# Halves kept apart in chunked attention, FFN rows rounded whole, and filler products left out

## The chip, the cores and the metric

The kernel runs on one core of a Trainium2 chip. The metric is the device time of one execution in microseconds. A core has five engines with a queue each: TensorE (PE in the profile, PEld its weight loads), VectorE (DVE), ScalarE (ACT), GpSimd (POOL) and SyncE (SP, which issues the DMAs). Each engine takes its instructions strictly in the written order; semaphores are all that orders one engine against another.

## The reference

The input x is 4 x 1024 x 256 (batch, time, channel). It is normalised, and three things are added up: x itself, an RWKV-6 attention, and a gated FFN whose inputs and weights are rounded to a 4-bit grid.

```python
xn = layernorm(x)
# attention: 4 heads of 64, per head a 64 x 64 state S
w_in, k_in, v_in, r_in, g_in = xn + (shift(xn) - xn) * miu     # miu from a small LoRA
k, v, r, g = k_in @ Wk.T, v_in @ Wv.T, r_in @ Wr.T, silu(g_in @ Wg.T)
d = exp(-exp(td_miu + tanh(w_in @ td_A) @ td_B))               # decay per step and channel
y_t = r_t @ (S + u * k_t^T v_t);  S = d_t * S + k_t^T v_t      # 1024 steps in order
att = (groupnorm(y) * g) @ Wo.T
# FFN: blocks of 16, scale = max|block| / 6, values to {0, .5, 1, 1.5, 2, 3, 4, 6}
h = silu(q(xn) @ q(w_gate).T) * (q(xn) @ q(w_up).T)            # 704 wide
out = x + att + q(h) @ q(w_down).T
```

## The kernel before

Time is cut into 8 chunks of 128 steps, and all four batches of a chunk are worked on together; two heads share the 128 partitions, so there are 8 pairs `hb` of (half of the channels, batch) and 16 units of (batch, head).

Inside a chunk the attention weights of a query on the keys before it are built in seven levels. At level n, with m = 2^n, the chunk is cut into blocks of m; the queries of each odd block meet the keys of the even block before it. TensorE makes the products of a level (`level`, L378), VectorE multiplies the queries by the decay over their block (`rescale_queries`, L1051), GpSimd the keys (`rescale_keys`, L1313), and only then can the next level start. A product covers more keys than the level needs, so the wanted blocks are picked out of PSUM into the tile `att` (keys on partitions, 16 units x 128 queries): levels 0 to 3 by VectorE's `copy_predicated` with a mask (`keep_level`, L1064; 128 x 1024 elements each), levels 4 to 6 by ScalarE copies of whole blocks (`keep_block`, L668). Level products alternate between the PSUM tiles `pair[0]` and `pair[1]`. Level 6 is the lower half of the keys against the upper half of the queries. `recurrence` (L446) then multiplies `att` with the values `vv` and adds the part from the state.

The FFN of a chunk has 4 rows b (one per batch), each in two halves of 352 columns, so 8 units u = 2b and 2b + 1. Each goes through: `gate_up` on TensorE (L340, 12 products), `silu` on ScalarE, `ffn_product` on VectorE, which also frees the PSUM for the next `gate_up`, then the rounding of the hidden values: `ffn_scale` (block maxima, reciprocal, normalise: L1017, L1019, L905), `hidden_abs` on ScalarE (the magnitude, L719), `ffn_round` (two instructions, L909 and L911), `scale_hidden` on GpSimd (L1302). A row's `hidden_transposes` (TensorE), `hidden` (ScalarE's evacuation, L731 and L732) and `down` (TensorE) follow, and `add_down` on VectorE. In the rounding steps the tile `hv` holds four half rows, `hsc` and `hmg` two.

Each chunk has two stages, written out in order for every engine: `front(step)`, which does the recurrence and the rest of the chunk before (FFN units 4 to 7, group norm, output projection) mixed into the token mixing and projections of this chunk, and `levels(step)`, which does the seven levels with FFN units 0 to 3 between them. The first chunk's front prepares the weights instead; after the last chunk, `finish` does the rest of it. In the levels TensorE's order from the second chunk on is: level 0, bonus sums, level 1, transposes of the previous chunk's FFN row 3, gate/up 0, level 2, filler, gate/up 1, level 3, filler, gate/up 2, level 4, filler, gate/up 3, level 5, down of the previous row 3, level 6, transposes of row 0. A filler (`keep_busy`, L354, matmul in L358) is three 512-column products of which nothing is used. ScalarE's order there is silu 0, hidden_abs 0, silu 1, silu 2, hidden_abs 1, keep_block 4, silu 3, keep_block 5 and 6.

In the front, TensorE transposes FFN row 2 behind the key projection and ahead of the decay products (L524 to L531). GpSimd's `levels` holds the bonus product (L1382, 1024 wide, reads `vv`) behind the key rescale of level 3.

Of the kernel before, what the change touches and what calls it, by code (L numbers as in the profile page):

```python
# [68 lines left out]
MASK_AT = {m: L - L // m for m in LEVELS}  # L69
# [30 lines left out]
def before(step, n=1):  # L100

    return step * n
# [13 lines left out]
def build(nc, x, vecs, w_lora, b_lora, td_a, td_b, w_proj, w_gu, w_dn, ident, masks, head_ones, out):  # L116
    with ExitStack() as ctx:
# [6 lines left out]
        masks_sb = sb("masks_sb", [P, L], U32)  # L124
# [40 lines left out]
        att = sb("att", [P, UNITS, L])  # L165
# [9 lines left out]
        hmg = sb("hmg", [P, 2, HI], BF16)  # L175
        hsc = sb("hsc", [P, 2, 2, NB])
# [62 lines left out]
        def hidden_blocks(u):  # L239
            return hv[:, u % 4, :, 0:BLOCK]  # L240

# [56 lines left out]
        def _(pe):  # L298
# [55 lines left out]
            def keep_busy(step, n):  # L354

                pe.wait_ge(s_hxt, before(step, 4))
                for _ in range(n):
                    pe.matmul(ft[:, 0:N], wgu_hi[:, 0, 0:P], xqt_hi[:, 0, :], start=True, stop=True)  # L358

            def hidden_transposes(step, b):  # L360
                pe.wait_ge(s_hx, before(step, 8) + 2 * b + 2)
# [16 lines left out]
            def level(step, n):  # L378
# [67 lines left out]
            def recurrence(step, more=True):  # L446
# [6 lines left out]
                for hb in range(HBS):  # L453
# [135 lines left out]
            def levels(step, more=True, tail=True):  # L589
# [18 lines left out]
                if tail:  # L608
                    keep_busy(step, 3)
                gate_up(step, 2)  # L610
                level(step, 4)
                if tail:
                    keep_busy(step, 3)
# [26 lines left out]
        def _(act):  # L640
# [27 lines left out]
            def keep_block(step, n):  # L668
# [4 lines left out]
                blocks = L // (2 * m)  # L673
                for c in range(2 if m == HS else 1):
                    for pair_of in range(blocks):
                        keys, queries = slice(2 * m * pair_of, 2 * m * pair_of + m), slice(2 * m * pair_of + m, 2 * m * (pair_of + 1))
                        if m == HS:
                            held = slice(c * HS + pair_of * m, c * HS + (pair_of + 1) * m)
# [774 lines left out]
```

## Time and profile before

| | |
|---|---|
| median of 3 runs | 760.27 us (759.39 to 760.49) |
| span of the profiled execution, first to last instruction | 756.8 us |
| median of the runs less that span | 3.5 us |
| TensorE busy | 661.7 us, 87% |
| VectorE busy | 632.4 us, 84% |
| GpSimd busy | 335.2 us, 44% |
| ScalarE busy | 291.1 us, 38% |
| mean granted TensorE clock | 0.978 |

The profile is of one execution. Times in it count from the first instruction. The granted clock is TensorE's, 1.00 being 2.4 GHz and 0.50 being 1.2 GHz. "<-" behind an idle time names the instruction that ended it. Busy times of an engine include waits that begin after the instruction has started, so the same shape can have different durations.

### The profile page before, as it was taken

Reading aid. Unit: us, or ns where it says so; the run is one execution under the profiler, and the core shown is the slowest. Engines: PE = TensorE matmul, PEld = TensorE weight load, DVE = VectorE, ACT = ScalarE, POOL = GpSimd, SP = SyncE. Lnnn points to the kernel's source line nnn. Section 1 sums busy time; section 2 is a strip of 40 time slices with the busy share of each in tenths; the row PEclk is TensorE's granted clock in tenths of the full one; section 3 lists DMA queues with packets and bytes.
Section 4 is the critical chain, followed back from the end, with each engine's and each line's share of the span. In section 5 each row is a group of like instructions: output and inputs, shape, how many; then the busy total and the mean of one; then the engine's idle time right before and its main releaser. Section 6 shows DMA issues by size and latency. Waiting matters only on the chain.

```text
span 756.8 us, 17222 instructions
## 1 busy us (share of the span) xinstructions
PE 661.7 (87%) x6873; PEld 481.5 (64%) x6873; DVE 632.4 (84%) x1093; ACT 291.1 (38%) x508; POOL 335.2 (44%) x245
## 2 busy tenths in 40 slices
PE   0386669999999999999999999999999999999986
PEld 0143558567767677567766587567766587576765
DVE  1799887799888898799888898889888898889773
ACT  1133045432635326442535235342535226343312
POOL 2356354533453355533553354632554344722540
PEclk9979799999999999999999999999999999999999
DMA  6100000000000000010000100000000100000000
GB/s 196 64 0 29 2 1 3 1 28 3 30 1 1 29 3 29 0 29 3 29 1 1 29 3 29 1 29 2 30 0 1 29 3 30 1 0 2 31 1 28
DMA packets 14081, 13.77 MB, mean 18 GB/s; under 512 B 1920, under 2 KB 13760, under 8 KB 14016
## 3 DMA queue, kind: packets, MB, share of 16 engines
q1 hardware_dynamic: 14016, 12.79, 5.3%
q8 instruction: 54, 0.88, 0.5%
q14 instruction: 11, 0.09, 0.0%
HBM read 8.60 MB, written 4.19 MB: 17 GB/s over the span
## 4 chain that ended last, share of the span: by engine, by line
DVE 32%; issue 24%; PE 17%; POOL 17%; ACT 6%; SPq 2%; DMA 1%; POOLq 0%; DVEq 0%; ACTq 0%
POOL xx L1293 5%; POOL kk L1320 4%; PE pair L336 3%; PE ft L375 3%; DVE xx L993 3%; DVE dt L1045 2%; DVE att L1079 2%; DVE att L1081 2%; DVE hv L909 2%; POOL xv L1274 2%; DVE hv L1009 2%; PE pair L459 2%; DVE hsc L1017 2%; DVE rr L1060 1%; PE pair L462 1%
## 5 line engine op out<-in xcount | busy, mean ns | idle before, releaser
L1293 POOL TENSOR_TENSOR xx<-xx,xnt 128x1024 f32<-128x1024 f32 x32 | 71.7, 2239 | 83.8 <-DVE xx L993 83.8
L1302 POOL TENSOR_TENSOR raw<-hv,hsc 128x352 f32<-128x352 f32 x64 | 50.8, 793 | 111.9 <-DVE hv L911 111.9
L375 PE MATMUL ft<-wdn,raw 128*128 128x256 f32 (+1 forms) x384 | 96.1, 392 | 3.5 <-ACT raw L732 3.5
L350 PE MATMUL gu<-wgu_hi,xqt_hi 128*128 128x352 f32 x256 | 89.6, 350 | 10.2 <-DVE hv L1009 10.2
L1320 POOL TENSOR_TENSOR kk<-kk,dt 128x512 f32<-128x512 f32 x48 | 58.6, 1221 | 87.5 <-PE pair L412 76.6
L336 PE MATMUL pair<-xx,wproj 128*128 128x512 f32 x192 | 91.3, 621 | 6.0 <-POOL xx L1293 6.0
L711 ACT ACTIVATE sg<-gu 128x352 f32<-128x352 f32 x64 | 29.7, 464 | 146.1 <-PE gu L350 146.0
L412 PE MATMUL pair<-rr,kk 64*64 64x64 f32 (+1 forms) x2880 | 69.1, 228 | 18.7 <-DVE bon L1214 9.9
L375 PEld LDWEIGHTS ft<-wdn,raw 128*128 128x128 f32 (+1 forms) x384 | 68.3, 189 | 25.6 <-issue 14.0
L350 PE MATMUL gu<-wgu_hi,xqt_lo 128*128 128x352 f32 x256 | 82.6, 323 | 0.0
L350 PE MATMUL gu<-wgu_lo,xqt_hi 128*128 128x352 f32 x256 | 82.5, 322 | 0.0
L412 PEld LDWEIGHTS pair<-rr,kk 64*64 64x64 f32 (+1 forms) x2880 | 59.4, 139 | 31.5 <-issue 15.7
L336 PEld LDWEIGHTS pair<-xx,wproj 128*128 128x128 f32 x192 | 36.0, 197 | 60.8 <-issue 60.8
L993 DVE SCALAR_TENSOR_TENSOR xx<-pair,vec,dxt 128x512 f32<-128x512 f32 x80 | 55.4, 743 | 19.9 <-PE pair L325 19.9
L350 PEld LDWEIGHTS gu<-wgu_hi,xqt_hi 128*128 128x128 f32 x256 | 48.0, 188 | 28.1 <-DVE hv L1009 19.6
L719 ACT ACTIVATE hmg<-hv 128x352 bf16<-128x352 f32 x64 | 31.7, 496 | 60.5 <-DVE hv L905 60.4
L909 DVE SCALAR_TENSOR_TENSOR hv<-hmg,hv 128x352 f32<-128x352 bf16 x64 | 48.4, 757 | 7.7 <-ACT hmg L719 7.5
L911 DVE SCALAR_TENSOR_TENSOR hv<-hmg,hv 128x352 f32<-128x352 bf16 x64 | 49.3, 770 | 2.2
L350 PEld LDWEIGHTS gu<-wgu_lo,xqt_hi 128*128 128x128 f32 x256 | 48.2, 188 | 0.2
L350 PEld LDWEIGHTS gu<-wgu_hi,xqt_lo 128*128 128x128 f32 x256 | 48.1, 188 | 0.0
L905 DVE SCALAR_TENSOR_TENSOR hv<-hv,hsc 128x352 f32<-128x352 f32 x64 | 45.1, 705 | 2.2
L1060 DVE TENSOR_TENSOR rr<-rr,dt 128x512 f32<-128x512 f32 x48 | 42.4, 883 | 4.2 <-PE pair L402 3.9
(146 smaller groups left out, 1341.4 us busy)
## 6 DMA issues: line engine op xcount, KB each, us to landing
xl<-in_x SPq DMA_DIRECT2D x8, 512.0 KB, 3.8
out<-raw SPq DMA_DIRECT2D x8, 512.0 KB, 2.8
raw<-in_w_gu SPq DMA_DIRECT2D x1, 1408.0 KB, 9.5
wproj<-in_w_proj SPq DMA_DIRECT2D x1, 1280.0 KB, 6.4
raw<-in_w_dn SPq DMA_DIRECT2D x1, 704.0 KB, 10.1
wblora<-in_b_lora SPq DMA_DIRECT2D x10, 32.0 KB, 1.8
walora<-in_w_lora SPq DMA_DIRECT2D x1, 160.0 KB, 3.0
wtdb<-in_td_b SPq DMA_DIRECT2D x2, 64.0 KB, 2.2
```

The source lines that it names most:

```text
L336: mm = pe.matmul(to[:, h * N:(h + 1) * N], wproj[:, w, k, h * P:(h + 1) * P], xx[:, f, k, :], start=(k == 0), stop=(k == HALVES - 1))
L350: mm = pe.matmul(gu[:, part * 512:part * 512 + HI], xs[:, k, b * L:(b + 1) * L], ws[:, k, c0:c0 + HI], start=(n == 0), stop=(n == len(term ...
L375: mm = pe.matmul(dn, hxt[0:w, t, :], wdn[0:w, t, :], start=(t == 0), stop=(t == KT - 1))
L412: mm = pe.matmul(to[keys, c0:c0 + HS].rearrange("p (n m) -> p n m", m=m), kk[rows, hb, keys], odd, start=True, stop=True)
L905: return v.scalar_tensor_tensor(to, blocks, factor, bcast(over, BLOCK), ALU.mult, ALU.mult)
L909: v.scalar_tensor_tensor(blocks, binade, FLAT, blocks, ALU.max, ALU.add).then_inc(dve_own, dve_did.one())
L911: return v.scalar_tensor_tensor(blocks, binade, FLAT, blocks, ALU.max, ALU.subtract, reverse1=True)
L993: ins = v.scalar_tensor_tensor(xx[:, f, h, :], src[:, h * N:(h + 1) * N], lam, dxt[:, h, :], ALU.add, ALU.mult)
L1060: v.tensor_tensor(r, r, bcast(over, m), ALU.mult).then_inc(s_rup, 1)
L1293: pool.tensor_tensor(x3, x3, xnt0, ALU.add).then_inc(s_xx, 1)
L1302: pool.tensor_tensor(blocked(to), hidden_blocks(u), bcast(hsc[:, u % 2, 0, :], BLOCK), ALU.mult).then_inc(s_hx, 1)
L1320: pool.tensor_tensor(k, k, bcast(over, m), ALU.mult).then_inc(s_kup, 1)
```

## The change

- `att` becomes two tiles of 64 queries a unit: `near` (each query's own half of the keys) and `far` (queries of the upper half). `keep_level` copies 128 x 512 elements; `level` makes products of 64 keys x 32 odd queries within each half, always per half (32 instead of 30 a level for levels 0 to 5). `keep_far` copies the upper half of `near` into `far` and then evacuates level 6 there. A second copy of the values, `vlow`, is zero in the upper 64 partitions and serves the lower queries; ScalarE makes it ahead of `vv`.
- The rounding of hidden values works on a whole row of 704: `ffn_scale`, `ffn_round`, `hidden_abs` and `scale_hidden` take b instead of u, and are called half as often, behind the second half's product. Semaphores count 4 instead of 8 a chunk.
- `keep_busy` and its three calls a chunk are gone.
- The orders of ScalarE, VectorE and GpSimd change with it.

```diff
-            def keep_busy(step, n):
-                pe.wait_ge(s_hxt, before(step, 4))
-                for _ in range(n):
-                    pe.matmul(ft[:, 0:N], wgu_hi[:, 0, 0:P], xqt_hi[:, 0, :], start=True, stop=True)
...
@@ level (TensorE)
-                    for keys in ((slice(0, HS), slice(HS, L)) if hb else (slice(0, L),)):
+                    for half in (slice(0, HS), slice(HS, L)):
                         for q in range(2):
                             rows = slice(q * HS, q * HS + HS)
-                            odd = rr[rows, hb].rearrange("p (n two m) -> p n two m", two=2, m=m)[:, :, 1, :]
+                            odd = rr[rows, hb, half].rearrange("p (n two m) -> p n two m", two=2, m=m)[:, :, 1, :]
                             c0 = (q * HBS + hb) * HS
-                            mm = pe.matmul(to[keys, c0:c0 + HS].rearrange("p (n m) -> p n m", m=m), kk[rows, hb, keys], odd, start=True, stop=True)
+                            mm = pe.matmul(to[half, c0:c0 + HS // 2].rearrange("p (n m) -> p n m", m=m), kk[rows, hb, half], odd, start=True, stop=True)
@@ recurrence (TensorE)
-                            mm = pe.matmul(to[t, q * HS:(q + 1) * HS], att[:, q * HBS + hb, t], vv[:, n, q], start=False, stop=(q == 1))
+                            keys, values = (far, vv) if t.start else (near, vlow)
+                            mm = pe.matmul(to[t, q * HS:(q + 1) * HS], keys[:, q * HBS + hb, :], values[:, n, q], start=False, stop=(q == 1))
@@ levels (TensorE)
-                if tail:
-                    keep_busy(step, 3)
...
@@ new on ScalarE
+            def keep_far(step):
+                act.wait_ge(s_keep, before(step, KEPT) + 2)
+                act.copy(far[HS:P], near[HS:P]).then_inc(act_own, act_did.one())
+                act.wait_ge(s_lev, through(step, 7))
+                for c in range(2):
+                    src = pair[1][c * HS:(c + 1) * HS].rearrange("p (q i c) -> p q i c", q=2, c=HS)[:, :, 0:HBS // 2, :]
+                    ins = act.copy(far[0:HS].rearrange("p (q i c) t -> p q i c t", q=2, c=2)[:, :, :, c, :], src)
...
+            def hidden_abs(step, b):
+                act.wait_ge(s_hnorm, before(step, 4) + b + 1)
+                if b:
+                    act.wait_ge(s_hqn, before(step, 4) + b)
...
+                act.activation(blocked(hmg[:]), row_blocks(b), ACT.Abs, scale=HALF_STEP).then_inc(s_habs, 1)
@@ front (ScalarE)
-                    hidden_abs(prev, 4)
...
-                    hidden_abs(prev, 5)
+                    hidden_abs(prev, 2)
...
+                act.copy(vlow[0:HS], pair[0][0:HS].rearrange("p (n q j) -> p n q j", q=2, j=HS)).then_inc(act_own, act_did.one())
                 act.copy(vv[:], pair[0][:].rearrange("p (n q j) -> p n q j", q=2, j=HS)).then_inc(s_v, 1)
...
@@ finish (ScalarE)
                 silu(step, 4)
                 hidden(step, 1)
-                hidden_abs(step, 4)
                 silu(step, 5)
-                hidden_abs(step, 5)
+                hidden_abs(step, 2)
                 silu(step, 6)
-                hidden_abs(step, 6)
                 silu(step, 7)
-                hidden_abs(step, 7)
+                hidden_abs(step, 3)
                 hidden(step, 2)
@@ levels (ScalarE)
                 silu(step, 0)
+                silu(step, 1)
                 hidden_abs(step, 0)
-                silu(step, 1)
                 silu(step, 2)
-                hidden_abs(step, 1)
                 keep_block(step, 4)
                 silu(step, 3)
                 keep_block(step, 5)
-                keep_block(step, 6)
+                keep_far(step)
...
-                hidden_abs(step, 2)
+                hidden_abs(step, 1)
                 hidden(step, 0)
-                hidden_abs(step, 3)
@@ VectorE
+            def ffn_scale(step, b):
+                v.wait_ge(s_hm, before(step, 8) + 2 * b + 2)
...
+                sc = hsc[:, b % 2]
+                v.tensor_reduce(sc[:, 0, :], row_padded(b), AX.X, ALU.max, apply_absolute_value=True).then_inc(dve_own, dve_did.one())
                 v.wait_ge(dve_own, dve_did.total())
+                v.reciprocal(sc[:, 1, :], sc[:, 0, :]).then_inc(dve_own, dve_did.one())
                 v.wait_ge(dve_own, dve_did.total())
+                normalise(row_blocks(b), row_blocks(b), sc[:, 1, :], 6.0 * BELOW).then_inc(s_hnorm, 1)
@@ keep_level (VectorE)
-                nb = L // (2 * m)
+                nb = HS // (2 * m)
...
-                to = att[:].rearrange("p u (n two m) -> p u n two m", two=2, m=m)
-                data = pair[1 - n % 2][:].rearrange("p (u n m) -> p u n m", u=UNITS, m=m)
+                to = near[:].rearrange("p u (n two m) -> p u n two m", two=2, m=m)
+                data = pair[1 - n % 2][:].rearrange("p (u c) -> p u c", c=HS)[:, :, 0:HS // 2].rearrange("p u (n m) -> p u n m", m=m)
@@ front (VectorE)
                     ffn_product(prev, 4)
-                    ffn_scale(prev, 4)
...
-                    ffn_round(prev, 4)
...
                     ffn_product(prev, 5)
-                    ffn_scale(prev, 5)
+                    ffn_scale(prev, 2)
...
-                    ffn_round(prev, 5)
+                    ffn_round(prev, 2)
@@ levels (VectorE)
                 ffn_product(step, 0)
-                ffn_scale(step, 0)
                 rescale_queries(step, 2)
-                ffn_round(step, 0)
                 keep_level(step, 2)
                 ffn_product(step, 1)
                 rescale_queries(step, 3)
-                ffn_scale(step, 1)
+                ffn_scale(step, 0)
                 keep_level(step, 3)
                 ffn_product(step, 2)
                 rescale_queries(step, 4)
-                ffn_round(step, 1)
+                ffn_round(step, 0)
...
-                ffn_scale(step, 2)
-                ffn_scale(step, 3)
-                ffn_round(step, 2)
-                ffn_round(step, 3)
+                ffn_scale(step, 1)
+                ffn_round(step, 1)
@@ GpSimd
+            def scale_hidden(step, b):
+                pool.wait_ge(s_hqn, before(step, 4) + b + 1)
...
+                pool.tensor_tensor(blocked(hx[:, b % 2, :]), row_blocks(b), bcast(hsc[:, b % 2, 0, :], BLOCK), ALU.mult).then_inc(s_hx, 1)
@@ front (GpSimd)
                 if tail:
-                    scale_hidden(prev, 3)
+                    scale_hidden(prev, 1)
                     y_centre(prev)
-                    scale_hidden(prev, 4)
...
                     y_scale(prev)
-                    scale_hidden(prev, 5)
+                    scale_hidden(prev, 2)
...
-                    scale_hidden(prev, 6)
-                    scale_hidden(prev, 7)
+                    scale_hidden(prev, 3)
@@ levels (GpSimd)
                 rescale_keys(step, 1)
                 rescale_keys(step, 2)
-                scale_hidden(step, 0)
                 rescale_keys(step, 3)
...
                 rescale_keys(step, 4)
-                scale_hidden(step, 1)
+                scale_hidden(step, 0)
                 rescale_keys(step, 5)
...
                 rescale_keys(step, 6)
-                scale_hidden(step, 2)
```

## Rows read from the trace of the kernel before

**Rows 1.** One middle chunk: engines' busy time (instructions), granted clock, DMA share, GB/s.
```profile
304.10:389.97 85.87, 81.17 (x863) 59.29 (x862) 75.04 (x131) 36.28 (x65) 38.86 (x29) 1.00 0.04 14
```

**Rows 2.** Timeline of TensorE in one levels stage: start us, duration us, what.
```profile
437.04 1.41 PE L412 MATMUL pair<-rr,kk 64*128 64x64 f32 x60
438.39 0.96 PE L358 MATMUL ft<-xqt_hi,wgu_hi 128*128 128x512 f32 x3
439.24 0.42 PE L350 MATMUL gu<-wgu_hi,xqt_hi 128*128 128x352 f32 x1
...
441.39 1.41 PE L412 MATMUL pair<-rr,kk 64*128 64x64 f32 x60
...
448.73 0.43 PE L350 MATMUL gu<-wgu_hi,xqt_hi 128*128 128x352 f32 x1 [0.29 <-DVE hv L1009]
...
455.09 0.33 PE L395 MATMUL pair<-rr,kk 64*128 64x64 f32 x2
```

**Rows 3.** Two lines by shape: durations in ns, least, median and most.
```profile
L905 DVE SCALAR_TENSOR_TENSOR hv<-hv,hsc x64: 524/527/1332, 93.0 to 740.5; 128x352 f32<-128x352 f32 x64
...
L1311 POOL TENSOR_TENSOR raw<-raw,wsc x6: 1383/1386/2249, 30.8 to 81.7; 128x704 f32<-128x704 f32 x6
```

**Rows 4.** Timeline of the other engines in the same levels stage.
```profile
443.29 1.11 POOL L1320 TENSOR_TENSOR kk<-kk,dt 128x512 f32<-128x512 f32 x1
...
444.35 2.36 POOL L1382 TENSOR_TENSOR raw<-vv,bon 128x1024 f32<-128x1024 f32 x1
...
445.76 1.33 DVE L905 SCALAR_TENSOR_TENSOR hv<-hv,hsc 128x352 f32<-128x352 f32 x1
...
446.24 0.46 ACT L711 ACTIVATE sg<-gu 128x352 f32<-128x352 f32 x1 [4.31 <-PE gu L350]
```

**Rows 5.** Timeline of the front stage where FFN row 2 is rounded.
```profile
396.73 1.16 DVE L905 SCALAR_TENSOR_TENSOR hv<-hv,hsc 128x352 f32<-128x352 f32 x1
...
397.45 2.20 POOL L1331 TENSOR_TENSOR yy<-yy,gns 128x1024 f32<-128x1024 f32 x1
...
399.13 0.90 DVE L909 SCALAR_TENSOR_TENSOR hv<-hmg,hv 128x352 f32<-128x352 bf16 x1
...
400.67 0.79 POOL L1302 TENSOR_TENSOR raw<-hv,hsc 128x352 f32<-128x352 f32 x1 [1.02 <-DVE hv L911]
...
401.51 0.66 PE L368 MATMUL ft<-consts,raw 128*128 128x128 f32 x4 [0.19 <-POOL raw L1302]
```

**Rows 6.** The masked copies into att at m of 2, 4 and 8: ns as above.
```profile
L1079 DVE COPY_PREDICATED att<-masks_sb,pair x24: 1234/1256/2462, 89.3 to 704.5; 128x1024 f32<-128x1024 uint32 x24
```

**Rows 7.** Groups of instructions by line: count, busy us, mean ns, idle before.
```profile
L1017 DVE TENSOR_REDUCE hsc<-hv 128x22 f32<-128x374 f32 x64 | 34.4, 538 | 2.4
L719 ACT ACTIVATE hmg<-hv 128x352 bf16<-128x352 f32 x64 | 31.7, 496 | 60.5 <-DVE hv L905 60.4
...
L1019 DVE RECIPROCAL hsc<-hsc 128x22 f32<-128x22 f32 x64 | 18.6, 291 | 2.2
...
L896 DVE TENSOR_REDUCE wsc<-raw 128x44 f32<-128x704 f32 x6 | 5.3, 878 | 0.0
...
L923 DVE SCALAR_TENSOR_TENSOR yy<-yy,sg 128x704 f32<-128x704 f32 x3 | 2.7, 894 | 0.1
...
L900 DVE RECIPROCAL wsc<-wsc 128x44 f32<-128x44 f32 x6 | 2.6, 428 | 0.2
```

**Rows 8.** Granted clock (behind the five engines' busy times) in two short stretches.
```profile
62.04:65.46 3.42, 3.21 (x9) 2.20 (x10) 3.34 (x5) 1.66 (x2) 3.42 (x3) 0.50 0.00 0
739.80:742.40 2.60, 0.04 (x2) 0.02 (x1) 1.94 (x5) 1.30 (x4) 0.23 (x1) 1.00 0.00 0
```

**Rows 9.** Timeline of TensorE and VectorE: an early idle, and the last chunk's end.
```profile
62.25 1.51 PE L426 MATMUL gu<-consts,raw 128*128 128x128 f32 x6 [2.01 <-DVE wgu_lo L953]
...
731.64 0.52 DVE L1009 TENSOR_TENSOR hv<-gu,sg 128x352 f32<-128x352 f32 x1 [0.22 <-ACT sg L711]
...
742.38 0.92 PE L375 MATMUL ft<-wdn,raw 128*128 128x256 f32 x3 [2.56 <-ACT raw L732]
```

More of the change, by code:

```diff
@@ L68 @@
 DT_AT = {m: 2 * HBS * L - 2 * HBS * L // m for m in LEVELS + [L]}
-MASK_AT = {m: L - L // m for m in LEVELS}
+MASK_AT = {m: HS - HS // m for m in LEVELS[:-1]}
 class Count:
@@ L164, in build @@
         bon = sb("bon", [P, B, H])
-        att = sb("att", [P, UNITS, L])
+        near = sb("near", [P, UNITS, HS])
+        far = sb("far", [P, UNITS, HS])
+        vlow = sb("vlow", [P, HBS, 2, HS])
         ktok = sb("ktok", [P, HALVES * B, P])
@@ L672, in keep_block @@
                 act.wait_ge(s_lev, before(step, 7) + n + 1)
[L673 to L678, printed above, removed]
[L679 to L686 removed]
+                blocks = [(half, at) for half in range(2) for at in range(0, HS, 2 * m)]
+                for half, at in blocks:
+                    keys = slice(half * HS + at, half * HS + at + m)
+                    src = pair[1 - n % 2][keys].rearrange("p (u c) -> p u c", c=HS)[:, :, at // 2:at // 2 + m]
+                    ins = act.copy(near[keys, :, at + m:at + 2 * m], src)
+                    if (half, at) != blocks[-1]:
+                        ins.then_inc(act_own, act_did.one())
+                ins.then_inc(s_keep, 1)
+            def keep_far(step):
[5 more added lines that the diff above has]
+                    ins = act.copy(far[0:HS].rearrange("p (q i c) t -> p q i c t", q=2, c=2)[:, :, :, c, :], src)
+                    if c == 0:
+                        ins.then_inc(act_own, act_did.one())
                 ins.then_inc(s_keep, 1)
@@ L828, in front @@
                 if tail:
-                    hidden_abs(prev, 7)
+                    hidden_abs(prev, 3)
                 act.wait_ge(s_gmm, through(step))
@@ L1002, in ffn_product @@
                 v.wait_ge(s_sg, before(step, 8) + u + 1)
-                if u >= 4:
-                    v.wait_ge(s_hx, before(step, 8) + u - 3)
-                elif later(step):
-                    v.wait_ge(s_hx, before(step, 8) + u - 3)
+                if u >= 4 or later(step):
+                    v.wait_ge(s_hx, before(step, 4) + u // 2 - 1)
                 else:
@@ L1194, in finish @@
                 y_stats(step)
-                ffn_unit(step, 4)
+                ffn_product(step, 4)
                 add_down(step, 1)
-                ffn_unit(step, 5)
-                ffn_unit(step, 6)
-                ffn_unit(step, 7)
+                ffn_product(step, 5)
+                ffn_scale(step, 2)
+                ffn_round(step, 2)
+                ffn_row(step, 3)
                 gated(step)
@@ L1359, in front @@
                 if tail:
-                    scale_hidden(prev, 6)
-                    scale_hidden(prev, 7)
+                    scale_hidden(prev, 3)
             def finish(step):
-                scale_hidden(step, 3)
+                scale_hidden(step, 1)
                 y_centre(step)
                 y_scale(step)
-                for u in range(4, 8):
-                    scale_hidden(step, u)
+                scale_hidden(step, 2)
+                scale_hidden(step, 3)
             def levels(step, more=True, tail=True):
@@ L1395, in _ @@
             pool.memset(state[:], 0.0)
-            pool.memset(att[:], 0.0).then_inc(s_pinit, 1)
+            pool.memset(vlow[:], 0.0)
+            pool.memset(near[:], 0.0).then_inc(s_pinit, 1)
             pool.wait_ge(s_pinit, 1)
@@ L1425 @@
     s = np.arange(P)
-    masks = np.zeros((P, L), np.uint32)
-    for m in LEVELS:
-        for n in range(L // (2 * m)):
-            masks[:, MASK_AT[m] + n] = (s // (2 * m) == n) & (s % (2 * m) < m)
+    masks = np.zeros((P, HS), np.uint32)
+    for m in LEVELS[:-1]:
+        for n in range(HS // (2 * m)):
+            masks[:, MASK_AT[m] + n] = (s % HS // (2 * m) == n) & (s % (2 * m) < m)
     head_ones = np.zeros((P, 2 * HALVES), np.float32)
```

76 lines of the change are left out of this document (23 added, 53 removed).

## The prediction

> **What bounds the kernel now.** I read the time by stage first, then each engine's instructions in order of time through one middle chunk, then the durations by shape.
>
> A middle chunk takes 85.87 us, and the five others between 132 and 648 us agree within 0.1 us. In it TensorE is busy for 81.17 us, VectorE for 75.04, ScalarE and GpSimd for less than 40 [rows 1]. So the reader should not look for the bound on VectorE, where this change takes most work away. TensorE works nearly without a gap, and only what shortens its queue, or closes its 4.7 us of gaps, shortens a chunk. Part of that queue is filler: three wide products after level products 2, 3 and 4, 0.85 us each time (438.39 to 439.24) [rows 2].
>
> The second thing to see is how VectorE and GpSimd hold each other up. The normalising instruction of line 905 needs 0.53 us at 352 columns [rows 3], yet took 1.33 us at 445.76, because GpSimd's bonus product (L1382) ran from 444.35 to 446.71 and the instruction ended 0.38 us after it [rows 4]. It is the same at 399.13, behind GpSimd's y_scale [rows 5]. I take it as a rule of this trace: a VectorE instruction with both inputs in SBUF ends about 0.4 us after a GpSimd instruction under way, if its own time is 0.53.
>
> **The change, part by part.** Time is counted on the chunk that begins near 376 us.
>
> *Keeps.* copy_predicated goes from 1024 to 512 elements: the 2-wide one (and the 1-wide one, taken like it) from 2.46 us to some 1.35, the 4- and 8-wide ones from 1.25 to some 0.7 [rows 6], 3.3 us of VectorE a chunk. Worth nothing by itself, since TensorE bounds; it matters only where TensorE waits for VectorE.
>
> *Level products.* 32 instead of 30 for each of six levels, with 32 columns instead of 64; the profile lists two records for each, 60 in 1.35 us from first to next instruction (437.04 to 438.39) [rows 2], or 22.5 ns each. No row shows 32 columns. If time went with columns a level would fall to 0.72 us; if each record costs the same, it rises to 1.44. I take 1.44, since every product still loads a 64-column weight tile of its own and the count of instructions, not their width, stayed. The Trainium skill (TensorE: Matmul & The Clock Gate, "Wait — 56ns, not 53.3ns?") gives start-to-start a floor of about 25 ns however few the columns; by that the 64 records would take 1.60 us. The row, a little under that floor, decides here.
>
> *Rounding 704 wide.* Rows at 704 exist in the weights' preparation: reduction 0.88 us (748 elements: 0.92), reciprocal 0.43, the like instruction of line 923 0.89, GpSimd's product 1.38; the narrow ones take 0.54, 0.29, 0.53 and 0.79 [rows 3, 5, 7]. The magnitude step on ScalarE is 0.50 at 352 columns; at 704 it lies between 0.50 and 1.0 [rows 7], and I take 0.79. Two narrow passes (two times 0.54 + 0.29 + 3 x 0.53) therefore become one of 4.0 us instead of 4.8 in VectorE work. But the chain of one pass, from product to scaled result, grows: +0.38 (reduction), +0.14, +0.36 (normalise), +0.29 (magnitude), twice +0.36 (round), +0.59 (GpSimd), in all +2.5 us. And the first half, which used to be rounded early, now waits for the second. Where a consumer waits for such a row, this is a loss.
>
> *Fillers out, the levels stage.* Without fillers TensorE does product 2 at 437.1, gate/up 1 right behind it at 438.6 (before: 439.24), product 3 at 440.7 (before: 441.39), gate/up 2 at 442.1, product 4 from 444.2 to 445.6 (a gate/up is 2.1 us, from 439.24 to 441.39). The next, gate/up 3 (448.73 before), waits for ffn_product 2, which needs silu 2 [rows 2]. ScalarE's new order puts silu 2 behind hidden_abs of row 0, and that waits for the wide normalise; before, silu 2 ran at 446.24, as soon as gate/up 2 was done [rows 4]. I follow it: product 3 ends at 442.1; query rescale 0.65 (an estimate: 512 columns, between the 0.53 at 352 and the 0.89 at 704), reduction 0.92, reciprocal 0.43, so normalise is issued at 444.25. GpSimd does its key rescale (1.1 us, after the query rescale) until 443.9, then the bonus product, 2.36 by its row, or some 1.8 if that row holds a wait for VectorE, as y_scale, of the same width, ran 1.76 us from the end of the normalise at 397.89: until 445.7 to 446.25 [rows 4, 5]. Normalise ends 0.75 us later, 446.5 to 447.0; magnitude 0.79, silu 0.46 [rows 4], product 0.5 [rows 9], with hand-overs of 0.05: gate/up 3 starts at 448.4 to 448.9, where it started before. The 2.55 us of filler taken out come back as one idle stretch of 2.8 to 3.3 us on TensorE. From there to product 6 it is gate/up, a product and down as before (6.36 us plus 0.1), and VectorE, whose round is 0.75 us wider there, arrives about when TensorE does. Levels: -0.3 to +0.4 a chunk, I take +0.1.
>
> *The front stage.* TensorE reaches the transposes of FFN row 2 at about 401.3 and waited 0.19 us there for GpSimd's scaling (401.51). That chain starts with product 5, behind streams that TensorE itself paces, so it does not move earlier. Normalise was issued at 396.73; behind the wider reduction and reciprocal it comes at 397.25, is held by the GpSimd add that ends near 397.5 (y_scale follows at 397.45), and is done at 398.25 (before 397.89). So y_scale ends near 400.0 (before 399.65); the round, held until then, takes 0.75 and 0.9, to 401.7 (before about 400.6); the scaling 1.38, to 403.1 (before 401.46) [rows 5]. TensorE waits 1.85 us instead of 0.19. Behind it in TensorE's queue stand the decay products, then the exponentials on ScalarE, the decay tree, and the rest of the front, all paced by TensorE: +1.65 us. Short gaps of TensorE later in the front, part of the 4.7 us, may swallow some 0.2 of it, where a round no longer collides with a GpSimd add. Front: +1.45, with bounds +0.6 (each of eight steps 0.1 us cheaper) and +2.2 (a GpSimd instruction of this kind gets in ahead of the normalise).
>
> *Hidden edits.* The added ScalarE copies (vlow before vv, and the far half, each 1024 elements, an estimate of 1.1 to 1.5 us by the 0.50 for 352 [rows 7]) lie in ScalarE gaps: vv is next wanted by TensorE behind the whole output projection and a gate/up (2.1 us), and the far half is copied while product 6 is awaited. Without that cover each would cost its length a chunk.
>
> *First and last chunk.* The first has no fillers to lose and the same chain to gate/up 3, with the keeps shorter ahead of it; I take an estimate of -0.5, within 0 and -3.3 (all of the keeps). In the last, nothing overlaps two rows: product 5 (731.64) to the down product of row 2 (742.38, waiting for ScalarE) took 10.7 us [rows 9]. Now ScalarE's evacuation stands behind the magnitude of row 3: one wide pass with its product (5.5), product 6 (0.5), gate/up 7 (2.1), silu and product 7 (1.0), reduction to magnitude (3.1), evacuation some 0.9, in all 13.1: +2.4.
>
> *The clock.* Granted clock in a middle chunk is 1.00 [rows 1], the 2.4 GHz level. TensorE stood idle for 2.01 us before 62.25, and from 62.04 to 65.46 the clock was 0.50 (1.2 GHz), though it then worked nearly throughout; but idle for 2.56 us before 742.38 it kept 1.00 [rows 8, 9]. So an idle stretch of 2 to 3 us can cost the clock or not. One fall costs half of 3.4 us, 1.7; in the levels some 1.4, as VectorE gives a little slack. I take a fall in half of the seven levels (+4.9) and one in the last chunk (+1.7), none in the front.
>
> **Sum.** Front 7 x 1.45 = 10.2; levels 0.7; first -0.5; last 2.4; clock 6.6: +19.4. The profiled span is 756.8, so 776.2; the median of the runs lies 3.5 above the span, which I keep: 779.7 us. Without falls it is 773.
>
> **Rivals.**
> - *No fall of the clock* (0.24): 773 us; the idle of 2.56 us speaks for it.
> - *The clock falls at nearly every new gap* (0.17): 7 x (1.4 + 1.7) and 3.4 in the last chunk instead of 6.6: 798 us. The Trainium skill, on the same page ("What's actually happening"), says that the clock is throttled by default and that activity releases it, which speaks against taking out fillers just as a stall comes in. The idle before 62.25 agrees, that before 742.38 doesn't.
> - *The fillers' time is returned* (0.10): gate/up 3 doesn't wait, so the levels lose 2.55 us of filler and 0.6 of waits: (-3.1 + 1.45) x 7 + 2.4 - 0.5 gives 751 us, faster. For it: VectorE loses 3.3 us of keeps a chunk. It decides once gate/up 3 starts before 447.2 on this count, that is, if normalise slips in ahead of the bonus product and more; against it stands silu 2 behind the magnitude.
> - *The front stall is half as long and levels gain 0.7* (0.06): within 0.2% or a few us over.
>
> My own forecast, some falls, has 0.43 (774 to 787). A difference of 0.2%, 1.5 us, is about what this measurement can tell. Faster 0.10, same 0.04, slower 0.86. The range 767 to 792 leaves out the filler rival and the upper part of the falls.
>
> **What would show it.** Right: the PE row of the transposes in the front waits some 1.9 us for GpSimd's scaling; gate/up 3 in each chunk waits 2.8 us or more for VectorE; silu 2 starts at the end of hidden_abs; the middle chunk takes 87.4 us or more; a granted clock under 1.00 behind the gate/up wait. Wrong: a level of 60-odd records takes well under 1.3 us, TensorE's gaps don't grow, or a chunk is under 85.5.

## The result and the profile after

The changed kernel takes 794.0 us (792.2 to 794.5, 4 runs) against 759.8 for the kernel before (758.8 to 760.5) on the same chip: ratio 1.044, 95% interval 1.042 to 1.046. It is slower, as forecast, and 2 us beyond the range. The span of the profiled execution is 790.0 us and the mean granted clock 0.933 (756.8 and 0.978 before).

First the windows of the changed kernel: two neighbouring chunks, two levels stages (from the start of product 0 to that of the second part of product 6; the second is the last chunk's), two front stages (from there to the next product 0), and two short stretches. The columns are those of [rows 1]; the granted clock stands behind the five engines. The last row is a front of the kernel before.

```profile
301.68:389.06 87.38, 78.38 (x877) 58.06 (x877) 65.64 (x111) 37.40 (x63) 40.38 (x25) 0.98 0.04 13
389.06:482.49 93.43, 84.44 (x877) 62.87 (x877) 65.02 (x112) 37.41 (x63) 40.44 (x25) 0.91 0.04 12
...
355.14:381.32 26.18, 21.49 (x485) 19.22 (x485) 19.77 (x34) 8.12 (x16) 13.45 (x10) 0.93 0.01 2
712.18:741.06 28.88, 24.31 (x485) 21.50 (x484) 16.94 (x23) 8.08 (x16) 12.28 (x8) 0.82 0.01 2
...
293.93:355.14 61.21, 56.90 (x393) 38.84 (x392) 45.88 (x78) 29.28 (x47) 26.93 (x15) 1.00 0.06 18
381.32:444.10 62.78, 58.48 (x394) 39.77 (x393) 45.87 (x78) 29.30 (x47) 26.93 (x15) 0.97 0.05 18
...
415.00:419.00 4.00, 3.83 (x18) 2.63 (x19) 3.26 (x3) 1.28 (x3) 2.25 (x2) 0.57 0.00 0
463.00:474.00 11.00, 10.00 (x87) 8.48 (x87) 6.29 (x17) 4.38 (x10) 4.28 (x5) 0.53 0.00 0
```
```profile
369.44:429.07 59.63, 56.89 (x393) 38.83 (x392) 51.27 (x93) 28.80 (x49) 27.46 (x18) 1.00 0.06 18
```

Before, every middle chunk took 85.9 us at clock 1.00 [rows 1]. Now two chunks with the same instructions differ by 6 us, and with them the clock: 0.98 and 0.91. A fall is a stretch at a granted clock of 0.50. The second chunk holds three falls, at 415, 449 and 463. The seven chunks behind the first, up to the start of the last product 6, hold eleven falls, eight of 3.4 us and three of 10.2 us: six of the seven levels stages have one at the wait for gate/up 3, two of these have another behind the wait for the bonus sums, and three of the seven fronts have one at the transposes of row 2.

Now the timeline of the changed kernel: one levels stage, a front, and the last chunk.

```profile
355.14 1.14 PE L414 MATMUL pair<-rr,kk 64*64 64x32 f32 x64
356.21 0.98 PE L600 MATMUL pair<-consts,ee 128*64 128x64 f32 x26
359.03 1.14 PE L414 MATMUL pair<-rr,kk 64*64 64x32 f32 x64 [1.67 <-DVE bon L1204]
...
369.05 1.90 POOL L1362 TENSOR_TENSOR raw<-vv,bon 128x1024 f32<-128x1024 f32 x1
...
369.46 2.24 DVE L901 SCALAR_TENSOR_TENSOR hv<-hv,hsc 128x704 f32<-128x704 f32 x1
...
371.73 0.79 ACT L721 ACTIVATE hmg<-hv 128x704 bf16<-128x704 f32 x1 [4.94 <-DVE hv L901]
372.43 0.45 ACT L713 ACTIVATE sg<-gu 128x352 f32<-128x352 f32 x1
...
373.49 0.43 PE L358 MATMUL gu<-wgu_hi,xqt_hi 128*128 128x352 f32 x1 [2.83 <-DVE hv L1003]
...
415.17 1.20 PE L370 MATMUL ft<-consts,raw 128*128 128x128 f32 x6 [1.97 <-POOL raw L1285]
...
759.93 0.53 DVE L1003 TENSOR_TENSOR hv<-gu,sg 128x352 f32<-128x352 f32 x1 [2.19 <-ACT sg L713]
...
772.34 0.79 ACT L721 ACTIVATE hmg<-hv 128x704 bf16<-128x704 f32 x1 [2.95 <-DVE hv L901]
...
773.92 4.74 PE L377 MATMUL ft<-wdn,raw 128*128 128x256 f32 x12 [2.62 <-ACT raw L734]
```

The chain to gate/up 3 can be read off: GpSimd's bonus product from 369.05 to 370.95, the wide normalise 0.75 us behind it, the magnitude, only then silu 2, its product, and TensorE after 2.83 us of waiting. The front's transposes wait 1.97 us [rows 5: 0.19], and the wait for the bonus sums, at level product 1, is 1.67 us. In the kernel before it was shorter:

```profile
347.06 1.42 PE L412 MATMUL pair<-rr,kk 64*128 64x64 f32 x60 [1.37 <-DVE bon L1214]
```

Last the durations of the changed kernel by shape (busy us in all, then mean ns of one).

```profile
L1285 POOL TENSOR_TENSOR raw<-hv,hsc 128x704 f32<-128x704 f32 x32 | 44.4, 1387 | 83.7 <-DVE hv L907 83.7
...
L1010 DVE TENSOR_REDUCE hsc<-hv 128x44 f32<-128x748 f32 x32 | 29.7, 929 | 0.5
...
L907 DVE SCALAR_TENSOR_TENSOR hv<-hmg,hv 128x704 f32<-128x704 bf16 x32 | 28.6, 892 | 1.1
...
L721 ACT ACTIVATE hmg<-hv 128x704 bf16<-128x704 f32 x32 | 25.2, 788 | 59.0 <-DVE hv L901 59.0
...
L1073 DVE COPY_PREDICATED near<-masks_sb,pair 128x512 f32<-128x512 uint32 x24 | 21.8, 906 | 0.0
...
L1012 DVE RECIPROCAL hsc<-hsc 128x44 f32<-128x44 f32 x32 | 13.7, 428 | 1.1
L1075 DVE COPY_PREDICATED near<-masks_sb,pair 128x512 f32<-128x512 uint32 x8 | 10.4, 1302 | 0.0
```

By stage, from the starts of the level products in both traces, the 33.2 us between the spans are:

| stretch | before | after | difference |
|---|---|---|---|
| to the end of the first levels | 107.64 | 108.92 | +1.3 |
| first front behind it | 63.93 | 68.10 | +4.2 |
| six later fronts | 59.62 to 59.64 | 61.11 to 61.20 (four), 62.78 (two) | +12.5 |
| seven levels | 26.11 to 26.27 | 25.16, 26.17 to 26.18 (three), 28.88, 30.56, 30.65 | +10.3 |
| from the last product 6 to the end | 43.99 | 48.94 | +4.9 |

The first front holds falls in both kernels. A later front is 59.6, 61.2 (61.1 ahead of the last levels) or 62.8 us, and nothing between. The last value has a fall in it, at 415 or 596.

### The profile page after: what moved, and what is told of

It reads as the page before. It is cut to its first block, busy times and chain, and to the rows that moved or that the text cites. A ratio compares the mean times of both kernels' runs of the same rounds, so it can differ in the third digit from the quotient of the medians.

```text
span 790.0 us, 17147 instructions
## 1 busy us (share of the span) xinstructions
PE 664.6 (84%) x7002; PEld 491.0 (62%) x7002; DVE 557.5 (71%) x933; ACT 299.6 (38%) x492; POOL 345.4 (44%) x214
## 4 chain that ended last, share of the span: by engine, by line
PE 38%; DVE 26%; issue 18%; POOL 9%; ACT 5%; SPq 2%; DMA 1%; DVEq 0%; POOLq 0%; ACTq 0%
PE gu L358 8%; PE ft L377 7%; DVE xx L989 4%; POOL xx L1279 3%; PE pair L344 3%; PE pair L494 3%; PE pair L414 3%; PE ft L370 3%; PE pair L461 2%; DVE dt L1039 2%; DVE hsc L1010 2%; PE pair L465 2%; DVE hv L905 2%; POOL xv L1260 2%; POOL kk L1303 2%
## 5 line engine op out<-in xcount | busy, mean ns | idle before, releaser
L1303 POOL TENSOR_TENSOR kk<-kk,dt 128x512 f32<-128x512 f32 x48 | 76.2, 1588 | 93.6 <-PE pair L414 79.3
L377 PE MATMUL ft<-wdn,raw 128*128 128x256 f32 (+1 forms) x384 | 103.6, 415 | 3.6 <-ACT raw L734 3.6
L1285 POOL TENSOR_TENSOR raw<-hv,hsc 128x704 f32<-128x704 f32 x32 | 44.4, 1387 | 83.7 <-DVE hv L907 83.7
L414 PE MATMUL pair<-rr,kk 64*64 64x32 f32 x3072 | 60.6, 232 | 19.9 <-DVE bon L1204 12.0
L414 PEld LDWEIGHTS pair<-rr,kk 64*64 64x64 f32 x3072 | 55.4, 148 | 30.4 <-issue 18.0
L1003 DVE TENSOR_TENSOR hv<-gu,sg 128x352 f32<-128x352 f32 x64 | 33.4, 522 | 39.1 <-ACT sg L713 39.1
L721 ACT ACTIVATE hmg<-hv 128x704 bf16<-128x704 f32 x32 | 25.2, 788 | 59.0 <-DVE hv L901 59.0
L733 ACT COPY raw<-ft 128x640 f32<-128x640 f32 x32 | 22.2, 692 | 61.4 <-PE ft L370 61.3
L901 DVE SCALAR_TENSOR_TENSOR hv<-hv,hsc 128x704 f32<-128x704 f32 x32 | 42.2, 1320 | 1.1
L1054 DVE TENSOR_TENSOR rr<-rr,dt 128x512 f32<-128x512 f32 x48 | 35.9, 748 | 9.7 <-PE pair L404 5.0
```

Source lines behind the costliest of these rows:

```text
L377: mm = pe.matmul(dn, hxt[0:w, t, :], wdn[0:w, t, :], start=(t == 0), stop=(t == KT - 1))
L414: mm = pe.matmul(to[half, c0:c0 + HS // 2].rearrange("p (n m) -> p n m", m=m), kk[rows, hb, half], odd, start=True, stop=True)
L901: return v.scalar_tensor_tensor(to, blocks, factor, bcast(over, BLOCK), ALU.mult, ALU.mult)
L1003: v.tensor_tensor(hidden_blocks(u), blocked(gu[:, 512:512 + HI]), blocked(sg[:, u % 2, :]), ALU.mult).then_inc(s_hm, 1)
L1054: v.tensor_tensor(r, r, bcast(over, m), ALU.mult).then_inc(s_rup, 1)
L1285: pool.tensor_tensor(blocked(hx[:, b % 2, :]), row_blocks(b), bcast(hsc[:, b % 2, 0, :], BLOCK), ALU.mult).then_inc(s_hx, 1)
```

## The experiments

**The three parts, alone and in pairs.** The change falls into halves (`near`, `far`, `vlow`, 32-column products, shorter keeps), wide rows (rounding by b instead of u) and fillers out. Each of five kernels takes some of the parts of the diff as they stand; wide rows with fillers out, the third pair, were not run. For instance, fillers put back into the changed kernel:

```diff
+                if tail:
+                    keep_busy(step, 3)
                 gate_up(step, 1)
                 level(step, 3)
+                if tail:
+                    keep_busy(step, 3)
```

Halves and wide rows, fillers kept. 

> The whole change, but with the three fillers a chunk put back. Theory A (wide rows bring in-order stalls, and the clock falls in the idle that opens there): the front stall stays (1.5 us a chunk, 10 in all, 2.5 in the last chunk), the idle before gate/up 3 is partly filled; 772 to 778 us, granted clock above 0.96. Rival B (the fillers alone held the clock, wide rows cost nothing): 760 or less, clock as before. Rival C (the half-width level products draw too little activity, fillers or not): clock still near 0.93, 785 or more.

Halves and no fillers, rows narrow. 

> The whole change, but with FFN rows rounded in halves of 352 as before; no fillers. A: no front stall, gate/up 3 waits little, so the time of the fillers is returned: 745 to 755 us, clock above 0.96. B: without fillers the clock falls as in the changed kernel: 780 or more. C: clock near 0.94, 770 or more.

Fillers out alone. 

> The kernel before with the fillers left out and nothing else. A: levels were held by VectorE too, so the idle is about one microsecond a level and few falls come of it: 755 to 763 us. B: the clock falls, 775 or more, clock under 0.95. C: as A.

Halves alone. 

> The kernel before with the halves kept apart and nothing else: fillers and narrow rows stay. A: level products are 0.3 us shorter each and VectorE has 3.3 us less a chunk, so a chunk loses 1.5 to 2.5 us: 742 to 750 us. B: the same. C: half-width products let the clock fall even with fillers: 765 or more, clock under 0.96.

Wide rows alone. 

> The kernel before with FFN rows rounded 704 wide and nothing else: fillers and one attention tile stay. A (the wide rows stall TensorE in the front, in the levels and in the last chunk, whatever the rest does): front 7 x 1.5 to 1.7, last chunk 2.5 to 5, levels 0 to 1.5 a chunk: 775 to 788 us. Rival B (wide rows cost much only because the half-width products let the clock fall): 768 or less.

| kernel | median us | ratio to before (95%) | front, no fall | levels, no fall | last chunk |
|---|---|---|---|---|---|
| before | 759.8 | 1 | 59.6 | 26.2 | 37.5 |
| fillers out | 761.5 | 0.999 to 1.002 | 59.6 | 26.2 | 40.5 |
| halves | 753.3 | 0.985 to 0.993 | 59.6 | 24.1 to 24.3 | 39.2 |
| halves, fillers out | 751.3 | 0.986 to 0.993 | 59.6 | 24.1 | 37.5 |
| wide rows | 791.1 | 1.037 to 1.047 | 61.2 | 26.9 | 43.4 |
| halves, wide rows | 785.9 | 1.029 to 1.036 | 61.2 | 25.7 | 43.0 |
| all three | 794.0 | 1.042 to 1.046 | 61.2 | 25.2 | 42.4 |

Ratios are to runs of the kernel before on the same chip. "No fall" is a stage without a fall in the profiled execution. "Last chunk" counts from the start of `y_bonus`, where VectorE adds the bonus product to the attention's y, to the end, falls included (one of 6.8 us in the 40.5). Narrow rows without fillers and fillers out alone came inside the range of their first theory. The other three missed it by 3 to 8 us, always on the longer side; halves and wide rows with fillers took the time of rival C, and six of its seven levels stages have a fall behind the bonus wait. The next experiment asks whether the narrow products or that wait bring such a fall.

The wide rows cost 31 to 43 us on each base, the halves gain 5 to 10, and fillers out is nothing by itself, though on top of the other two it costs 8. In the kernel with halves, wide rows and fillers, gate/up 3 waits half as long as in the changed kernel, and no fall follows that wait in any of the seven levels stages:

```profile
198.01 0.43 PE L358 MATMUL gu<-wgu_hi,xqt_hi 128*128 128x352 f32 x1 [1.35 <-DVE hv L1015]
```

Windows of one levels stage, of the kernel before, without its fillers, and with halves alone:

```profile
343.17:369.44 26.27, 24.30 (x470) 20.48 (x469) 23.77 (x39) 7.51 (x16) 11.42 (x11) 1.00 0.01 2
```
```profile
343.03:369.25 26.22, 21.73 (x462) 19.02 (x461) 23.72 (x39) 7.50 (x16) 11.39 (x11) 1.00 0.01 2
```
```profile
511.13:535.40 24.27, 22.16 (x494) 19.51 (x493) 20.58 (x39) 8.55 (x17) 11.88 (x11) 1.00 0.01 2
...
373.80:459.24 85.44, 80.60 (x886) 59.82 (x886) 71.80 (x131) 38.34 (x67) 39.30 (x29) 0.98 0.04 14
459.24:543.14 83.90, 79.06 (x886) 58.35 (x886) 71.84 (x131) 38.35 (x67) 39.35 (x29) 1.00 0.04 14
```

Without its fillers TensorE does 2.57 us less in this stage and the stage is as long as before, so TensorE does not set its length. The halves take 2.0 us from it. The last two rows are neighbouring chunks of one execution of halves alone: the fall of 3.4 us in the first costs 1.5 us, three quarters of the gain. In the wide rows alone, whose fillers stay, a chunk is 88.09 us at clock 1.00:

```profile
300.45:388.54 88.09, 81.12 (x862) 59.31 (x862) 69.92 (x112) 35.46 (x61) 38.36 (x25) 1.00 0.04 13
388.54:478.22 89.68, 82.71 (x862) 60.37 (x862) 69.91 (x112) 35.47 (x61) 38.36 (x25) 0.98 0.04 13
```

The first of these chunks is 2.2 us longer than before with no fall, 1.6 in the front and 0.6 in the levels, though VectorE is 5 us less busy than before: the loss is waiting.

**A filler where the halves stall.** Halves alone, and six unused products where TensorE waits 1.67 us for the bonus sums.

```diff
                 mm.then_inc(s_bonmm, 1)
+                if tail:
+                    fill_bonus(step, 6)
                 level(step, 1)
```

> Halves alone (e4) with six more filler products of 512 columns where TensorE waits for the copied bonus, behind the bonus sums and ahead of level product 1. A (the clock falls there because 32-column products and a longer wait leave TensorE too little to do): falls of the middle chunks vanish, a chunk is 83.9 us throughout, 742 to 748 us. Rival C (half-width products bring falls wherever they lie, or fillers delay the level): 751 or more.

Measured: 744.9 us (743.9 to 746.2), ratio 0.980 (0.976 to 0.984). Every middle chunk takes 83.8 to 83.9 us at clock 1.00. Without these fillers five of the seven levels stages had a fall; now none has, as the first theory forecast. The narrow products stayed, so filling the wait was enough.

**Moving the waits of the changed kernel.** Transposes of row 2 behind the decay products and `y_transposes`, with down 2 behind gate/up 6 and ScalarE's evacuation behind the exponentials:

```diff
-                if tail:
-                    hidden_transposes(prev, 2)
...
-                    down(prev, 2)
+                    hidden_transposes(prev, 2)
                     gate_up(prev, 6)
+                    down(prev, 2)
```

> The whole change, with the transposes of FFN row 2 moved in TensorE's queue behind the decay products and the group norm's transposes, its down product behind gate/up 6, and ScalarE's evacuation behind the exponentials. A: the wait of 1.96 us in the front goes, a chunk is 1.4 to 1.7 shorter and falls there vanish: 776 to 785 us. Rival D (the wait moves on to a later product, since GpSimd and VectorE are late for all of the front): 790 or more.

Silu 2 ahead of the magnitude of row 0, and `ffn_scale` of row 0 behind product 2:

```diff
-                hidden_abs(step, 0)
                 silu(step, 2)
+                hidden_abs(step, 0)
...
-                ffn_scale(step, 0)
                 keep_level(step, 3)
                 ffn_product(step, 2)
+                ffn_scale(step, 0)
```

> The whole change, with ScalarE's silu 2 ahead of hidden_abs of row 0, and VectorE's ffn_scale of row 0 behind ffn_product 2. A: gate/up 3 no longer waits 2.8 us behind normalise and magnitude, and the long falls of the clock behind it vanish: 1 to 2 us a chunk and about 4 us for each of three long falls: 768 to 782 us. Rival C: falls stay as they come from the half-width products: 786 or more.

Both at once, called the front mend and the levels mend from here on. 

> The changed kernel with both order mends at once: the transposes of row 2 later in the front, and silu 2 ahead of the magnitude of row 0, with no filler. Theory A (the wide row's chain is late wherever it is put; with silu 2 first the stall goes to product 6, as in the run with that mend alone): front 60.1 to 60.6, levels about 25.2 plus a fall behind product 6, chunks of 87 to 88.5 us, 768 to 780 us, no better than the front mend alone. Rival (the two stalls are separate and each mend takes its own away): chunks under 86, 765 us or less.

The front mend gives 769.0 us in the seven shorter of its nine runs (764.7 to 774.6; the others took 778.2 and 785.1), ratio 1.010 (1.006 to 1.014), better than either of its theories. Its profile is of the longest run, so only the front is read from it: 60.1 us, 1.1 less than 61.2. The levels mend gives 787.9 (ratio 1.031 to 1.039), which misses the 768 to 782 of its first theory; the time is the rival's, but why the falls came is not settled by it. Both give 783.5 (1.024 to 1.033), a miss for both theories: worse than the front mend alone. The timeline of TensorE with the levels mend, then with both:

```profile
293.14 0.40 PE L397 MATMUL pair<-rr,kk 64*128 64x64 f32 x2 [2.37 <-DVE rr L1054]
...
361.15 1.13 PE L414 MATMUL pair<-rr,kk 64*64 64x32 f32 x64 [1.67 <-DVE bon L1204]
```
```profile
371.65 1.14 PE L414 MATMUL pair<-rr,kk 64*64 64x32 f32 x64 [0.64 <-DVE rr L1052]
378.14 0.66 PE L397 MATMUL pair<-rr,kk 64*128 64x64 f32 x2 [2.37 <-DVE rr L1052]
```

Gate/up 3 no longer waits, and product 6 waits 2.37 us for VectorE's query rescale instead. In most chunks a fall of 6.8 us begins near there and runs into the front, which is 63.7 to 64.6 us long with the levels mend and 61.6 to 61.8 with both. With both there is also a fall of 3.4 us behind the bonus wait in every one of the seven levels stages, and the granted clock of the runs is 0.922 to 0.932, against 0.941 to 0.966 in those seven runs of the front mend. Why the falls are more with both is not shown.

**The clock held.** The changed kernel with unused products at its three waits; `fill` makes as many of them as its last argument says, behind a semaphore:

```diff
+                if tail:
+                    fill(s_hxt, before(step, 4) - 1, 5)
                 level(step, 1)
...
+                if tail:
+                    fill(s_hxt, before(step, 4), 9)
                 gate_up(step, 3)
...
                 if tail:
+                    fill(s_hxt, before(prev, 4) + 2, 6)
                     hidden_transposes(prev, 2)
```

> The changed kernel with unused 512-column products put where TensorE waits in each of the seven later chunks: five behind the bonus sums (it waits 1.67 us there), nine ahead of gate/up 3 (2.83 us), six ahead of the transposes of row 2 in the front (1.96 us), at 0.28 us each, so none should delay the product behind it. Theory A (the waits themselves cost little, the falls of the clock that follow them are the rest): every chunk at clock 1.00, 61.2 us of front plus about 25.1 of levels, 86.3 in all, so 767 to 776 us. Rival (the waits cost what they cost and the low clock only goes with them): chunks stay at 87.4 or more, 786 us or more.

Measured: 774.1 us (769.3 to 778.4), ratio 1.019 (1.013 to 1.024), inside what the first theory gave. The windows of it, a levels stage, a chunk and the last chunk's levels stage, and the timeline at gate/up 3:

```profile
346.19:371.61 25.42, 23.83 (x499) 20.26 (x498) 20.25 (x34) 8.11 (x16) 13.02 (x10) 1.00 0.01 3
...
379.35:465.98 86.63, 82.13 (x897) 60.22 (x897) 65.75 (x111) 37.40 (x63) 39.96 (x25) 1.00 0.04 13
...
692.64:717.19 24.55, 23.59 (x500) 20.34 (x499) 17.23 (x23) 8.08 (x16) 12.17 (x8) 1.00 0.01 3
```
```profile
361.63 2.34 PE L365 MATMUL ft<-wgu_hi 128*128 128x512 f32 x9
364.53 0.43 PE L358 MATMUL gu<-wgu_hi,xqt_hi 128*128 128x352 f32 x1 [0.56 <-DVE hv L1013]
```

No middle chunk has a fall any more, though gate/up 3 still waits for the same chain: 18.3 us behind the start of product 0 (346.19 to 364.53; in the changed kernel 355.14 to 373.49). The profile is of the shortest of the four runs, with a clock of 0.971; the others have 0.956 to 0.963, so some falls may be left in them. So the change costs 0.75 us a middle chunk by its waits (86.6 against 85.9), and the falls that the fillers take away cost some 20 us of the run (794.0 less 774.1). Most of what is left lies in the last chunk, which has no filler where it waits and still has falls: behind the start of `y_bonus` it is 43.4 us long, against 37.5 before.

Between the two profiled executions (790.0 and 767.1 us), 16.9 of the 22.9 us lie in the seven levels stages and 4.8 in the fronts. One fall of 3.4 us at gate/up 3 costs 0.75 us there (26.2 against 25.4), one of 10.2 us costs 4.3 (the last levels stage, 28.9 against 24.5), and one in a front 1.6 (62.8 against 61.2).

**Each keep twice.** Halves with the bonus filler, every masked copy of levels 0 to 3 executed twice, which changes no value, with a small reciprocal between the two.

```diff
+                    v.copy_predicated(...).then_inc(dve_own, dve_did.one())
+                    v.wait_ge(dve_own, dve_did.total())
+                    v.reciprocal(tiny[:, 1, :], ident_sb[:, 0:8]).then_inc(dve_own, dve_did.one())
                     ins = v.copy_predicated(...)
```

> The kernel with halves alone and fillers at the bonus wait (744.9 us, chunks 83.9), with each masked copy of levels 0 to 3 executed twice: VectorE gets 1.3 + 1.3 + 0.7 + 0.7 us more in a chunk, and a small reciprocal each, TensorE nothing. Theory A (VectorE's chain sets the levels, and the shorter keeps are what the halves gain): chunks go back to 85.5 to 87.5, 756 to 772 us. Rival (the shorter level products on TensorE are the gain, the keeps are hidden, as predicted): chunks stay near 83.9, 744 to 748 us.

Measured: 763.5 us (760.9 to 765.4), ratio 1.000 to 1.005, as the first theory forecast. Windows of it, a levels stage and a chunk:

```profile
347.84:374.05 26.21, 24.31 (x501) 20.38 (x500) 23.87 (x47) 8.55 (x17) 11.42 (x11) 1.00 0.01 3
...
295.94:381.79 85.85, 81.21 (x892) 59.22 (x892) 75.15 (x140) 38.36 (x67) 38.91 (x29) 1.00 0.04 14
```

With some 3.3 us given back to VectorE (23.87 us busy; before, 23.77) the stage is 26.2 us again, as before, though the level products on TensorE stayed short. So the halves gain by the shorter keeps, and the shorter products by themselves gain nothing that can be seen.

**Fillers in the first chunk too.** As the bonus filler run, with three, four and seven unused products ahead of gate/up 2, gate/up 3 and product 6 where no chunk came before:

```diff
+                else:
+                    fill(s_wlo, GU_GROUPS, 7)
                 level(step, 6)
```

> The same kernel with halves alone and fillers at the bonus wait, with 14 unused products put in the levels of the first chunk as well (three ahead of gate/up 2, four ahead of gate/up 3, seven ahead of level 6, where TensorE waits 0.95, 1.36 and 2.52 us). Theory A: the clock's fall at 105 to 116 us goes, the first chunk is 3 to 5 us shorter, 740 to 743 us. Rival (the first chunk waits for the weights' preparation on other engines, so the clock there costs nothing): 744 to 746 us.

Measured: 743.0 us (742.8 to 747.5), ratio 0.978 (0.973 to 0.983). The fall at 105 to 116 us is gone and the first chunk reaches its `y_bonus` at 117.9 instead of 118.8; against 744.9 the intervals overlap, so this last step is not settled. Both kernels are faster than the one before and the changed one.

## Why the prediction was wrong, by its own steps

**Front: right.** TensorE waits 1.89 to 1.97 us at row 2 (forecast 1.85), and a front without a fall is 1.6 us longer (1.45). Every wide duration came as taken: 0.93, 0.43, 0.89, 0.79, 1.39 us.

**The chain to gate/up 3: right.** It waits 2.83 us (2.8 to 3.3) by the mechanism named, the normalise ending behind the bonus product and silu 2 standing behind the magnitude. The Trainium skill (SBUF — State Buffer, "SBUF: two separate sides") says that a VectorE instruction with two inputs in SBUF and a GpSimd instruction that reads SBUF exclude each other; the 2.24 us of a normalise that takes 0.89 alone agree. The fillers' time comes back as idle, as forecast: fillers out alone, where the rows are narrow, gave 761.5 us too.

**Level products: mis-sized.** 64 records took 1.07 us (355.14 to 356.21), between the bounds of 0.72 and 1.44, not at the upper one that I took. A level of well under 1.3 us was one of the prediction's own signs of being wrong. The floor of about 25 ns that it cites would make 1.60; 16.7 ns a record were measured. The time gained at product 0 became wait for the bonus sums: 1.67 us, where the kernel before and the one with wide rows alone have 1.37.

**Keeps: wrong.** "Worth nothing by itself, since TensorE bounds" read one busy share over a chunk whose two stages have different bounds [rows 1]. In the levels TensorE works 24.30 of 26.27 us, but 2.57 of that is filler, and VectorE 23.77. Keeps twice shows it: 83.9 us a chunk becomes 85.85. So the levels with the clock held are 0.8 us shorter than before (25.42), where I had 0.1 longer: some 7 us over the seven.

**First and last chunk: too low.** Product 5 to the down product of row 2 takes 13.99 us (13.1 forecast, 10.7 before). From the last product 6 to the end it is 4.9 us longer, against 2.4 and 1.7 for a fall: two falls of 3.4 us lie in it, one in the down products (4.74 us instead of 3.05). The first chunk lost 1.3 us by the end of its levels instead of gaining 0.5: gate/up 3 waits 2.82 us there (1.08 before), the early fall ends at 91.3 us (85.9 before), and there are three falls between 101 and 119 us where the kernel before has one.

**The clock: the step that failed.** I took a fall in half of the seven levels at 1.4 us, none in the front and one at the end, 6.6 us. The run with the clock held puts it at some 20; between the two profiles the levels have 16.9 of it, where I had 4.9, and the fronts 4.8, where I had nothing. Four things were wrong. The wait for gate/up 3 was followed by a fall in six of seven levels, not in half. A fall need not be 3.4 us: three of these last 10.2 us, and such a one costs 4.3 us, while one of 3.4 us there costs only 0.75. The front falls in three of seven chunks. And a third kind of gap falls too, in two of seven levels: the bonus wait, which the prediction does not name. With the 1.44 us that I took for a level that wait would have shrunk; with 1.07 it grew by 0.3.

The sum without falls, 773, was nearly met (774.1), but by errors that cancel: the levels came out some 7 us shorter than counted, the fronts about 2 and the last chunk about 3.5 us longer, and the median of those runs lies 4.9 us above the one profiled. The rival of a fall at nearly every new gap (798) came closest, in part by luck: it has 9.8 us of falls for the levels, where 16.9 were measured, and 11.9 for the fronts, where 4.8 were. Not every gap fell, and some fell three times as long.

Open: why one gap is followed by a fall and the next alike is not, and why a fall is sometimes 10.2 us. How many falls an execution has also varies: the seven shorter runs of the front mend, the same instructions each time, took 764.7 to 774.6 us at clocks of 0.966 to 0.941. With wide rows alone the front's 1.97 us was followed by a fall in two of seven chunks, and in the changed kernel gate/up 3's 2.83 us by none in the first levels with a chunk behind them.

One thing can be read from the trace, and no run tests it. In the changed kernel the three falls of 10.2 us begin within the last 0.9 us of the wait for gate/up 3, and all eight of 3.4 us begin behind the end of their wait. Here are a long fall and the end of its wait, then a short one, whose wait ended at 373.49:

```profile
282.45:292.69 10.24, 9.39 (x85) 8.23 (x86) 6.28 (x17) 4.22 (x9) 4.13 (x4) 0.50 0.01 2
374.61:378.02 3.41, 3.41 (x70) 3.03 (x69) 3.24 (x13) 0.46 (x1) 1.39 (x1) 0.50 0.00 0
```
```profile
283.30 0.66 PE L358 MATMUL gu<-wgu_hi,xqt_hi 128*128 128x352 f32 x1 [2.84 <-DVE hv L1003]
```

It is no rule for every wait: with the levels mend some falls of 6.8 us begin behind the end of the wait for product 6.

## What to carry to other kernels

Read the busy shares stage by stage before naming the bound, and take filler out of them: work that is there to be thrown away makes its engine look like the bound. Merging two half passes saves instructions but delays the first result; ask who waits for it. A filler is worth nothing as work and can be worth much as cover: when it is taken out, price the clock at every gap of the stage, the old ones too, and put it where TensorE waits, not where it is busy.

## What the runs showed of the hardware

A fall of the granted clock to 0.5 can last 10.2 us while TensorE works: 10.00 of 11 us are busy from 463 to 474. The Trainium skill (TensorE: Matmul & The Clock Gate, "What's actually happening") says that activity releases the throttle; in this stretch it did so late. Waits of 1.67 us, and of 1.46 at gate/up 3 in the run with narrow rows, were followed by falls, though in that run the 1.67 at the bonus sums were followed by none. Nor were the 1.37 of the kernel before, or, with the clock held, waits of 0.3 to 0.6 and one of 1.11 in every middle chunk. And 32 columns cost 16.7 ns a record where 64 cost 22.5 [rows 2], so the width still counts there.
